# Attention and gated experts on eight cores: context chunk 0 and wk loaded first, value tiles around the turn of x, no second late value job

## Chip, cores and metric

The kernel runs on all 8 cores of one Trainium2 chip. Each core does one half of the rows (256 of 512) of one of the four batch entries and shares nothing with the others. The metric is the device time of one execution in microseconds, taken at the slowest core. The engines are TensorE (PE, its weight loads PEld), VectorE (DVE), ScalarE (ACT), GpSimd (POOL) and SyncE (SP), which issues every DMA.

## The reference

```
x = x + tanh(g_xattn) * attention(layernorm(x), ctx)      # 16 heads of 16, ctx of 1601 rows
  q = layernorm(x) @ wq + bq;  k = ctx @ wk + bk;  v = ctx @ wv + bv
  out = (softmax(q k^T / 4) v) @ wo + bo
x = x + tanh(g_ffn) * moe(layernorm(x))                   # 8 experts of 1024, all computed
  gates = entmax_1.5(x @ Wr + br), those under 1e-9 set to 0
  moe = sum over e of gates[e] * (relu(x @ W1[e] + b1[e]) @ W2[e] + b2[e])
```

D is 256, S per core 256, T 1601. All is fp32.

## The kernel before

The code is written engine by engine, and the order of each engine's instructions is the order of the calls; semaphores tie them together. Every fp32 operand of a large product is split into a high part (rounded by ScalarE or VectorE on the copy) and a low part (the rest, a subtraction on VectorE or POOL), and a product is three passes: high by high, and the two mixed ones.

The context comes transposed in four chunks of columns (402, 400, 400, 399 of 1601). The projections are jobs: `("k", m, c)` is one half m (128 columns of D) of the keys of chunk c (6 matmuls), `("v", n)` value tiles 2n and 2n+1 of 128 context rows each (12 matmuls; n = 6 is one tile of 65 rows), `("q",)` all of q, `("x",)` the turn (transposes) of the normalised x. Jobs go round a ring of PSUM banks 4 to 7; TensorE makes one (`project`), ScalarE copies it out with the bias (`evacuate`, semaphore `proj_read`, counted in the order of JOBS), and for keys, q and x VectorE makes the low part from the same bank (`low_part`, semaphore `low_made`, counted likewise). SyncE then stacks the high and low rows of keys and q of a group of two heads into `k_st` and `q_st` by DMA (`stack_k`, `stack_q`, `first_k`).

Attention goes by 8 groups of 2 heads. Ahead of a group's scores the maximum of each query row is taken from score units (`max_unit`, 8 a group: 2 row tiles by 4 chunks), read by VectorE (`maximum`, L721), and turned (`turn_max`) into rows of `q_st`, so that the exponent is taken without a shift. Units and jobs stand between each other by hand in TensorE's block. `pv_acc` is bank 7; the jobs of LATE_V are made after the scores of step 0 and 1 of the first group. `stay_warm` issues matmuls whose result nobody reads (78 at the start, 12 ahead of the first keys). The experts come after.

The order of the loads before is x, identity, chunk 0, wk, wq, columns (biases), chunk 1, wv, chunks 2 and 3:

```
JOBS = [("x",), ("k", 0, 0), ("k", 1, 0), ("q",), ("k", 0, 1), ("v", 0), ("v", 1), ("k", 0, 2), ("k", 0, 3),
        ("k", 1, 1), ("k", 1, 2), ("k", 1, 3), ("v", 2), ("v", 3), ("v", 4), ("v", 6), ("v", 5)]
LATE_V = {0: ("v", 6), 1: ("v", 5)}
```

## Time and profile before

| | before |
|---|---|
| median of 3 runs | 212.99 us (212.98 to 229.07) |
| profiled execution | 212.56 us |
| its span, slowest core (core 2) | 210.8 us |
| spans of the cores | 210.4 to 210.8 us |
| granted TensorE clock | 0.998 to 1.000 |
| busy: PE, DVE, ACT, POOL | 204.4, 165.6, 149.2, 37.7 us |

The span runs from the first to the last instruction of a core; the execution's time has 1.8 us more. Busy time of TensorE counts a matmul from its start to its modelled end, so neighbours overlap and the difference of starts is the pace.

### The profile page before, as it was taken

The numbers are of one execution on the slowest core, as the hardware profiler recorded it, in microseconds if no ns is written. First come the engines' busy times: TensorE is split into PE (matmuls) and PEld (weight loads), VectorE is DVE, ScalarE is ACT, GpSimd is POOL, SyncE is SP. The second block draws the span as 40 slices with busy tenths as digits, with TensorE's granted clock in tenths as the row PEclk, the third lists the DMA queues.
The fourth block names the chain that finished last, engine by engine and source line by source line (L and its number), as shares of the span: only waits on it lengthen the run. The fifth ranks groups of instructions, "written<-read, shape, count | busy, mean of one in ns | idle before, by whom it ended". The sixth has DMA issues, their size and how long they took to land.

```text
span 210.8 us, 4871 instructions; the slowest of 8 cores (210.4 to 210.8 us)
## 1 busy us (share of the span) xinstructions
PE 204.4 (97%) x1882; PEld 163.1 (77%) x1882; DVE 165.6 (79%) x329; ACT 149.2 (71%) x311; POOL 37.7 (18%) x57
## 2 busy tenths in 40 slices
PE   8999998999999999999999999999999999999993
PEld 8998876445554545544479999998999999999993
DVE  2596898889999899976854889887898788978552
ACT  2464425888889999898803978985888888888440
POOL 8127970000002350517001003100000000000000
PEclk9999999999999999999999999999999999999999
DMA  6973375739920006004100066655156655000001
GB/s 139 268 231 122 120 296 225 297 129 260 317 98 3 0 3 199 5 0 131 72 0 3 0 205 201 199 199 196 44 188 202 199 190 188 0 3 0 0 3 50
DMA packets 7079, 26.27 MB, mean 125 GB/s; under 512 B 1384, under 2 KB 3312, under 8 KB 5008
## 3 DMA queue, kind: packets, MB, share of 16 engines
q1 hardware_dynamic: 7056, 25.96, 37.8%
q8 instruction: 15, 0.25, 0.5%
q14 instruction: 8, 0.07, 0.1%
HBM read 19.98 MB, written 0.26 MB: 96 GB/s over the span
## 4 chain that ended last, share of the span: by engine, by line
PE 90%; ACT 5%; DVE 3%; issue 1%; DVEq 0%
PE psum L1274 22%; PE psum L1294 21%; PE psum L1197 13%; PE psum L1011 9%; PE psum L1073 7%; PE psum L1184 7%; PE psum L1004 5%; ACT prob L593 3%; DVE mx L721 1%; PE psum L1088 1%; ACT o_sb L583 1%; PE psum L1141 1%; PE psum L1103 1%; DVE divided L784 1%; PE psum L1324 1%
## 5 line engine op out<-in xcount | busy, mean ns | idle before, releaser
L721 DVE TENSOR_REDUCE mx<-psum 128x2 f32<-128x800 f32 (+2 forms) x64 | 61.5, 990 | 7.2 <-PE psum L1073 6.7
L593 ACT ACTIVATE prob<-psum 128x512 f32<-128x512 f32 (+1 forms) x112 | 57.3, 570 | 10.1 <-PE psum L1184 7.7
L838 DVE TENSOR_TENSOR w_lo<-w_raw,w_hi 128x512 fp32r<-128x512 f32 x56 | 38.5, 688 | 11.8 <-ACT w_hi L577 11.7
L577 ACT ACTIVATE w_hi<-w_raw 128x512 fp32r<-128x512 f32 x64 | 40.4, 631 | 0.0
L1294 PE MATMUL psum<-w_hi,h_hi 128*128 128x256 f32 x128 | 36.1, 282 | 0.0
L1294 PE MATMUL psum<-w_hi,h_lo 128*128 128x256 f32 x128 | 35.9, 281 | 0.0
L1294 PE MATMUL psum<-w_lo,h_hi 128*128 128x256 f32 x128 | 35.8, 280 | 0.0
L1197 PE MATMUL psum<-prob,v_sb 128*17 128x256 f32 (+1 forms) x416 | 35.1, 385 | 0.5
L1274 PE MATMUL psum<-xT_hi,w_hi 128*128 128x256 f32 x128 | 33.2, 281 | 0.0
L628 ACT ACTIVATE r_sb<-psum,cols_c 128x256 f32<-128x256 f32 x64 | 30.3, 473 | 4.2 <-PE psum L1274 3.0
L1274 PE MATMUL psum<-xT_hi,w_lo 128*128 128x256 f32 x128 | 32.9, 280 | 0.0
L858 DVE TENSOR_TENSOR h_lo<-r_sb,h_hi 128x256 fp32r<-128x256 f32 x64 | 26.9, 420 | 3.4 <-ACT r_sb L628 3.1
L1073 PE MATMUL psum<-k_st,q_st 64*128 64x400 f32 (+1 forms) x128 | 25.9, 410 | 0.5 <-DVE mx L721 0.4
L624 ACT ACTIVATE h_hi<-psum,cols_c 128x256 fp32r<-128x256 f32 x32 | 15.2, 476 | 15.0 <-PE psum L1274 14.9
L1274 PE MATMUL psum<-xT_lo,w_hi 128*128 128x256 f32 x128 | 25.4, 279 | 0.0
L1274 PEld LDWEIGHTS psum<-xT_hi,w_hi 128*128 128x128 f32 x128 | 24.1, 189 | 0.5 <-issue 0.5
L1184 PE MATMUL psum<-q_st,k_st 64*128 64x256 f32 (+1 forms) x208 | 24.1, 303 | 0.1
L1294 PEld LDWEIGHTS psum<-w_lo,h_hi 128*128 128x128 f32 x128 | 24.1, 188 | 0.0
L1294 PEld LDWEIGHTS psum<-w_hi,h_lo 128*128 128x128 f32 x128 | 24.1, 188 | 0.0
L1274 PEld LDWEIGHTS psum<-xT_hi,w_lo 128*128 128x128 f32 x128 | 24.1, 188 | 0.0
L1294 PEld LDWEIGHTS psum<-w_hi,h_hi 128*128 128x128 f32 x128 | 24.1, 188 | 0.0
L1073 PEld LDWEIGHTS psum<-k_st,q_st 64*128 64x128 f32 x128 | 11.7, 184 | 15.4 <-issue 10.7
(166 smaller groups left out, 272.7 us busy)
## 6 DMA issues: line engine op xcount, KB each, us to landing
w_raw<-in_W SPq DMA_DIRECT2D x16, 1024.0 KB, 5.3
k_st<-kp_hi SPq DMA_DIRECT2D x14, 200.2 KB, 2.3
k_st<-kp_lo SPq DMA_DIRECT2D x7, 200.2 KB, 2.3
ctx_raw<-in_ctxT SPq DMA_DIRECT2D x2, 400.0 KB, 7.9
q_st<-qp_hi SPq DMA_DIRECT2D x4, 128.0 KB, 2.2
ctx_raw<-in_ctxT SPq DMA_DIRECT2D x1, 402.0 KB, 6.1
ctx_raw<-in_ctxT SPq DMA_DIRECT2D x1, 399.0 KB, 9.3
k_st<-kp_hi SPq DMA_DIRECT2D x6, 50.0 KB, 1.9
```

Source lines behind the costliest of these rows:

```text
L577: eng.activation(dst, raw, ACT.Copy).then_inc(S_("we_hi"), 1)
L593: eng.activation(prob[gs % PR][0:r, 0:len(tiles), h, :], score_bank(gs, h)[0:r, 0:S * len(tiles)] .rearrange("p (n s) -> p n s", s=S), ACT ...
L628: eng.activation(r_sb[j % HR][:, :], bank[4 + j % 4][:, 0:S], ACT.Relu, bias=cols_c[:, B1 + j:B1 + j + 1]).then_inc(S_("relu_made"), 1)
L721: eng.tensor_reduce(mx2[:, g % 2, st, :, c], slot_of(item).rearrange("p (h t) -> p h t", h=HG)[:, :, 0:real_width(c)], AX.X, ALU.max).then ...
L838: eng.tensor_tensor(dst, raw, hi.bitcast(fp32), ALU.subtract).then_inc(S_("we_lo"), 1)
L858: eng.tensor_tensor(h_lo[j % HR][:, :], r_sb[j % HR][:, :], h_hi[j % HR][:, :].bitcast(fp32), ALU.subtract).then_inc(S_("h_split"), 1)
L1011: op = eng.matmul(out_ap, lhs(a, k), rhs(c, k), start=(n == 0 and clear), stop=(n == 3 * KT - 1), skip_group_check=True)
L1073: last = eng.matmul(slot_of(item)[:, 512 * h:512 * h + width(c)], q_st[rows, g, 128 * st:128 * st + 128], k_st[rows, g, chunk(c)], start=T ...
L1184: last = eng.matmul(score_bank(gs, h)[0:tile_rows(n), S * t:S * t + S], k_st[rows, g, n * TP:n * TP + tile_rows(n)], q_st[rows, g, :], sta ...
L1197: last = eng.matmul(pv_acc[o:o + VC, 0:S], v_sb[0:tile_rows(n), n, g * HG + h, :], prob[gs % PR][0:tile_rows(n), n % PAR, h, :], start=(n ...
L1274: last = eng.matmul(bank[4 + j % 4][:, 0:S], w1[e % 2][a][:, k, 128 * f:128 * f + 128], (xT_hi, xT_lo)[c][:, k, :], start=(n == 0), stop=( ...
L1294: last = eng.matmul(expert_out(e, i), (h_hi, h_lo)[a][j % HR][:, 128 * i:128 * i + 128], w2[e % 2][c][:, f, :], start=(f == 0 and (i == 0 ...
```

## The change

The loads are issued in another order: chunk 0, wk, x, wv, columns, identity, wq, chunks 1 to 3. Each job has a PSUM bank of its own in a table (JOB_BANK) in place of the ring, and waits for the job that had the bank before. The first keys stand ahead of the turn of x. The first value job (tiles 0 and 1) is written pass by pass around the turn of x (`first_values`), value tiles 2 and 3 stand before and after q, and value tiles 4 and 5 ahead of the first score unit in place of the second key chunk. q is two jobs, one a half; SyncE stacks the two copies of high rows of half 0 as soon as ScalarE has written them, and then the low ones. Tiles 10 and 11 (`("v", 5)`) are made before the turn of the first maxima, so that one late job is left. The low part of wq and that of chunk 2 go from VectorE to POOL, that of wv from POOL to VectorE; the high part of chunk 3 goes from VectorE to ScalarE. `project` waits by tile for the chunks that it reads. Fillers: 60 in place of 78, and 4 in place of 12 at two places.

```diff
@@ -170,12 +170,17 @@
-        JOBS = [("x",), ("k", 0, 0), ("k", 1, 0), ("q",), ("k", 0, 1), ("v", 0), ("v", 1), ("k", 0, 2), ("k", 0, 3),
-                ("k", 1, 1), ("k", 1, 2), ("k", 1, 3), ("v", 2), ("v", 3), ("v", 4), ("v", 6), ("v", 5)]
+        JOB_BANK = {("k", 0, 0): 4, ("k", 1, 0): 5, ("x",): 2, ("v", 0): 6, ("q", 0): 7, ("q", 1): 1, ("v", 1): 3,
+                    ("k", 0, 1): 4, ("v", 2): 5, ("k", 0, 2): 6, ("k", 0, 3): 7, ("k", 1, 1): 4, ("k", 1, 2): 5,
+                    ("k", 1, 3): 6, ("v", 3): 7, ("v", 4): 4, ("v", 5): 5, ("v", 6): 7}
+        JOBS = list(JOB_BANK)
         NJ = len(JOBS)
-        LATE_V = {0: ("v", 6), 1: ("v", 5)}
-        RING = 4
+        LATE_V = {0: ("v", 6)}
         job_at = {job: i for i, job in enumerate(JOBS)}
+
+        def same_bank_before(job):
+            users = [other for other in JOBS[:job_at[job]] if JOB_BANK[other] == JOB_BANK[job]]
+            return users[-1] if users else None
@@ -191,9 +196,8 @@
-        def stack_q(eng, m):
-            eng.wait_ge(S_("rows_set"), 1)
-            for j in range(NB):
+        def stack_q(eng, m, part):
+            for j in [j for j in range(NB) if QPARTS[j] == part]:
...
@@ -317,7 +319,7 @@
-        WARM_START, WARM_KEYS, WARM_COPY, WARM_TURN, WARM_NORM, WARM_SPLIT = 78, 12, 2, 4, 26, 4
+        WARM_START, WARM_KEYS, WARM_COPY, WARM_TURN, WARM_NORM, WARM_SPLIT = 60, 4, 2, 4, 26, 4
@@ -380,14 +382,14 @@
-                eng.dma_start(x_sb[:, :, :].rearrange("p i d -> p (i d)"), x).then_inc(S_("x_in"), 16)
-                eng.dma_start(ident[:, :], ident_in).then_inc(S_("ident_in"), 16)
                 load_chunk(0)
                 load_w("k", wk)
+                eng.dma_start(x_sb[:, :, :].rearrange("p i d -> p (i d)"), x).then_inc(S_("x_in"), 16)
+                load_w("v", wv)
+                eng.dma_start(cols_c[:, :], cols).then_inc(S_("cols_in"), 16)
+                eng.dma_start(ident[:, :], ident_in).then_inc(S_("ident_in"), 16)
                 load_w("q", wq)
-                eng.dma_start(cols_c[:, :], cols).then_inc(S_("cols_in"), 16)
                 load_chunk(1)
-                load_w("v", wv)
@@ -412,14 +414,18 @@
-                wait_low(eng, ("q",))
-                stack_q(eng, 0)
+                eng.wait_ge(S_("proj_read"), job_at["q", 0] + 1)
+                stack_q(eng, 0, 0)
+                wait_low(eng, ("q", 0))
+                stack_q(eng, 0, 1)
                 for c in range(1, NCH):
                     first_k_hi(c)
                     first_k_lo(c)
                 for g in range(1, GP):
                     stack_k(eng, g, 0, NCH, f"k_in{g}")
-                stack_q(eng, 1)
+                wait_low(eng, ("q", 1))
+                for part in range(2):
+                    stack_q(eng, 1, part)
@@ -469,7 +475,8 @@
-                weight_lo("v")
+                weight_lo("q")
+                ctx_lo(eng, 2)
...
@@ -539,24 +548,28 @@
...
                 ctx_hi(0)
                 weight_hi("k")
-                evacuate(("x",))
-                weight_hi("q")
+                weight_hi("v")
                 eng.wait_ge(S_("cols_in"), 16)
                 evacuate(("k", 0, 0))
-                weight_hi("v")
+                weight_hi("q")
                 evacuate(("k", 1, 0))
-                evacuate(("q",))
+                evacuate(("x",))
+                evacuate(("v", 0))
                 ctx_hi(2)
+                evacuate(("q", 0))
+                evacuate(("q", 1))
+                evacuate(("v", 1))
                 evacuate(("k", 0, 1))
-                evacuate(("v", 0))
-                evacuate(("v", 1))
+                ctx_hi(3)
+                evacuate(("v", 2))
...
@@ -675,31 +689,26 @@
-                def ctx_hi(c):
-                    eng.wait_ge(S_(f"ctx_in{c}"), 16)
-                    if c == NCH - 1:
-                        eng.wait_ge(S_("pad_made"), 1)
-                    eng.tensor_copy(cT_hi[:, :, chunk(c)], raw_chunk(c)).then_inc(S_(f"c_hi{c}"), 1)
-
+                def weight_lo(n):
+                    eng.wait_ge(S_(f"w{n}_hi"), 1)
+                    eng.tensor_tensor(w_lo[n][:, :, :], w_raw[n][:, :, :], w_hi[n][:, :, :].bitcast(fp32),
+                                      ALU.subtract).then_inc(S_(f"w{n}_split"), 1)
+
+                ctx_lo(eng, 0)
+                weight_lo("k")
                 eng.wait_ge(S_("x_in"), 16)
                 row_stats(0)
+                weight_lo("v")
                 normalise(0)
-                ctx_lo(eng, 0)
-                eng.wait_ge(S_("wk_hi"), 1)
-                eng.tensor_tensor(w_lo["k"][:, :, :], w_raw["k"][:, :, :], w_hi["k"][:, :, :].bitcast(fp32),
-                                  ALU.subtract).then_inc(S_("wk_split"), 1)
+                low_part(("k", 0, 0))
+                eng.wait_ge(S_("ctx_in1"), 16)
+                eng.tensor_copy(cT_hi[:, :, chunk(1)], raw_chunk(1)).then_inc(S_("c_hi1"), 1)
+                low_part(("k", 1, 0))
                 low_part(("x",))
-                eng.wait_ge(S_("wq_hi"), 1)
-                eng.tensor_tensor(w_lo["q"][:, :, :], w_raw["q"][:, :, :], w_hi["q"][:, :, :].bitcast(fp32),
-                                  ALU.subtract).then_inc(S_("wq_split"), 1)
-                ctx_hi(1)
                 ctx_lo(eng, 1)
-                low_part(("k", 0, 0))
-                low_part(("k", 1, 0))
-                low_part(("q",))
-                ctx_lo(eng, 2)
+                low_part(("q", 0))
+                low_part(("q", 1))
                 low_part(("k", 0, 1))
-                ctx_hi(3)
@@ -1013,15 +1022,13 @@
-                def project(job):
-                    at = job_at[job]
+                def project(job, tiles=None):
                     dst = ring_bank(job)
-                    if job in LATE_V.values():
-                        eng.wait_ge(S_("proj_read"), at)
-                    elif at >= RING:
-                        eng.wait_ge(S_("proj_read"), at - RING + 1)
-                        if at >= RING and JOBS[at - RING] in low_at:
-                            wait_low(eng, JOBS[at - RING])
+                    other = same_bank_before(job)
+                    if other:
+                        eng.wait_ge(S_("proj_read"), job_at[other] + 1)
+                        if other in low_at:
+                            wait_low(eng, other)
...
@@ -1145,30 +1155,54 @@
+                def first_values(*parts):
+
+                    for n, t in parts:
+                        a, b = ((0, 0), (1, 0), (0, 1))[n]
+                        eng.wait_ge(S_("wv_split" if b else "wv_hi"), 1)
+                        if a:
+                            eng.wait_ge(S_("c_lo0"), 1)
+                        for k in range(KT):
+                            last = eng.matmul(ring_bank(("v", 0))[:, D * t:D * t + D],
+                                              (cT_hi, cT_lo)[a][:, k, TP * t:TP * t + TP],
+                                              (w_hi, w_lo)[b]["v"][:, k, :], start=(n == 0 and t == 0 and k == 0),
+                                              stop=(n == 2 and k == KT - 1), skip_group_check=True)
+                    return last
+
+                first_keys()
+                stay_warm(WARM_KEYS, bank[0], warm_bf[:, :])
+                first_values((0, 0), (0, 1))
+                first_values((1, 0), (1, 1))
+                first_values((2, 0))
                 project(("x",))
+                first_values((2, 1)).then_inc(S_("proj_made"), 1)
+                project(("v", 1), (2,))
                 stay_warm(WARM_KEYS, bank[0], warm_bf[:, :])
-                first_keys()
-                project(("q",))
+                project(("q", 0))
+                project(("q", 1))
+                project(("v", 1), (3,))
                 project(("k", 0, 1))
-                project(("v", 0))
-                project(("v", 1))
-                project(("k", 0, 2))
+                project(("v", 2))
+                wait_low(eng, ("x",))
+                wait_low(eng, ("q", 1))
+                eng.wait_ge(S_("proj_read"), job_at["v", 1] + 1)
                 unit_at(0, 0)
                 unit_at(0, 1)
+                project(("k", 0, 2))
                 project(("k", 0, 3))
                 unit_at(0, 2)
                 project(("k", 1, 1))
                 unit_at(0, 3)
                 project(("k", 1, 2))
+                unit_at(0, 4)
                 project(("k", 1, 3))
-                unit_at(0, 4)
                 unit_at(0, 5)
-                project(("v", 2))
+                project(("v", 3))
                 unit_at(0, 6)
-                project(("v", 3))
+                project(("v", 4))
                 unit_at(0, 7)
                 unit_at(1, 0)
-                project(("v", 4))
+                project(("v", 5))
                 unit_at(1, 1)
                 turn_max(0)
                 unit_at(1, 2)
```

TensorE at the start, before (bank numbers left out; `cT` is the context, `warm_bf` the fillers, `ident,xn` the turn of x):

```order
L1004 MATMUL psum<-warm_bf 128x128 [waits warm_set]
L1004 MATMUL psum<-warm_bf 128x128 x77
L1037 MATMUL psum<-ident,xn 128x128 [waits xn_made,ident_in]
L1037 MATMUL psum<-ident,xn 128x128
L1037 MATMUL psum<-ident,xn 128x128 [waits xn_made]
L1037 MATMUL psum<-ident,xn 128x128
L1004 MATMUL psum<-warm_bf 128x128 x12
L1141 MATMUL psum<-cT_hi,wk_hi 128x402 [waits wk_hi,c_hi0]
...
L1141 MATMUL psum<-cT_lo,wk_hi 128x402 [waits c_lo0]
...
L1141 MATMUL psum<-cT_hi,wk_lo 128x402 [waits wk_split]
```

and with the change:

```order
L1013 MATMUL psum<-warm_bf 128x128 [waits warm_set]
L1013 MATMUL psum<-warm_bf 128x128 x59
L1151 MATMUL psum<-cT_hi,wk_hi 128x402 [waits wk_hi,c_hi0]
...
L1151 MATMUL psum<-cT_lo,wk_hi 128x402 [waits c_lo0]
...
L1151 MATMUL psum<-cT_hi,wk_lo 128x402 [waits wk_split]
...
L1013 MATMUL psum<-warm_bf 128x128 x4
L1166 MATMUL psum<-wv_hi,cT_hi 128x256 [waits wv_hi]
...
L1166 MATMUL psum<-wv_lo,cT_hi 128x256 [waits wv_split]
L1166 MATMUL psum<-wv_lo,cT_hi 128x256
L1044 MATMUL psum<-ident,xn 128x128 [waits xn_made,ident_in]
...
L1166 MATMUL psum<-wv_lo,cT_hi 128x256 [waits wv_split]
...
L1013 MATMUL psum<-warm_bf 128x128 x4
L1020 MATMUL psum<-xT_hi,wq_hi 128x256 [waits low_made,wq_split]
```

The keys stand first, the passes of the first value tiles on both sides of the turn of x, and q after four more fillers.

VectorE up to the low part of the first q, before:

```order
L643 BN_STATS stats<-x_sb 128x6 [waits x_in]
...
L655 TENSOR_SCALAR xn<-x_sb,mv,rstd 128x256 [waits rstd_made]
L655 TENSOR_SCALAR xn<-x_sb,mv,rstd 128x256
L290 TENSOR_TENSOR cT_lo<-ctx_raw,cT_hi 128x2x402 [waits c_hi0]
L689 TENSOR_TENSOR wk_lo<-wk_raw,wk_hi 128x512 [waits wk_hi]
L662 TENSOR_TENSOR xT_lo<-psum,xT_hi 128x512 [waits proj_read]
L693 TENSOR_TENSOR wq_lo<-wq_raw,wq_hi 128x512 [waits wq_hi]
L682 CAST cT_hi<-ctx_raw 128x2x400 [waits ctx_in1]
L290 TENSOR_TENSOR cT_lo<-ctx_raw,cT_hi 128x2x400 [waits c_hi1]
L672 SCALAR_TENSOR_TENSOR kp_lo<-psum,cols_c,kp_hi 128x402 [waits proj_read] x2
L672 SCALAR_TENSOR_TENSOR qp_lo<-psum,cols_c,qp_hi 128x256 [waits proj_read]
```

and with the change:

```order
L694 TENSOR_TENSOR wk_lo<-wk_raw,wk_hi 128x512 [waits wk_hi]
L656 BN_STATS stats<-x_sb 128x6 [waits x_in]
...
L663 TENSOR_SCALAR vpe<-mv 128x2 [waits stats_made]
L694 TENSOR_TENSOR wv_lo<-wv_raw,wv_hi 128x512 [waits wv_hi]
L668 TENSOR_SCALAR xn<-x_sb,mv,rstd 128x256 [waits rstd_made]
L668 TENSOR_SCALAR xn<-x_sb,mv,rstd 128x256
L686 SCALAR_TENSOR_TENSOR kp_lo<-psum,cols_c,kp_hi 128x402 [waits proj_read]
L705 CAST cT_hi<-ctx_raw 128x2x400 [waits ctx_in1]
L686 SCALAR_TENSOR_TENSOR kp_lo<-psum,cols_c,kp_hi 128x402 [waits proj_read]
L675 TENSOR_TENSOR xT_lo<-psum,xT_hi 128x512 [waits proj_read]
L292 TENSOR_TENSOR cT_lo<-ctx_raw,cT_hi 128x2x400 [waits c_hi1]
L686 SCALAR_TENSOR_TENSOR qp_lo<-psum,cols_c,qp_hi 128x256 [waits proj_read] x2
```

The low part of x stands behind the low parts of both keys of chunk 0 and the copy of chunk 1; the low part of wv stands between the statistics and the normalised rows.

ScalarE, before:

```order
L519 ACTIVATE cT_hi<-ctx_raw 128x2x402 [waits ctx_in0]
L515 ACTIVATE wk_hi<-wk_raw 128x512 [waits wk_in]
L527 ACTIVATE xT_hi<-psum 128x512 [waits proj_made]
L515 ACTIVATE wq_hi<-wq_raw 128x512 [waits wq_in]
L544 ACTIVATE kp_hi<-psum,cols_c 128x402 [waits proj_made,cols_in]
L515 ACTIVATE wv_hi<-wv_raw 128x512 [waits wv_in]
L544 ACTIVATE kp_hi<-psum,cols_c 128x402 [waits proj_made]
L544 ACTIVATE qp_hi<-psum,cols_c 128x256 [waits proj_made]
L544 ACTIVATE qp_hi<-psum,cols_c 128x256
L519 ACTIVATE cT_hi<-ctx_raw 128x2x400 [waits ctx_in2]
L544 ACTIVATE kp_hi<-psum,cols_c 128x400 [waits proj_made]
L533 ACTIVATE v_sb<-psum 128x32x16 [waits v_init,proj_made] x2
```

and with the change:

```order
L522 ACTIVATE wv_hi<-wv_raw 128x512 [waits wv_in]
L554 ACTIVATE kp_hi<-psum,cols_c 128x402 [waits proj_made,cols_in]
L522 ACTIVATE wq_hi<-wq_raw 128x512 [waits wq_in]
L554 ACTIVATE kp_hi<-psum,cols_c 128x402 [waits proj_made]
L536 ACTIVATE xT_hi<-psum 128x512 [waits proj_made]
L542 ACTIVATE v_sb<-psum 128x32x16 [waits v_init,proj_made]
L528 ACTIVATE cT_hi<-ctx_raw 128x2x400 [waits ctx_in2]
L554 ACTIVATE qp_hi<-psum,cols_c 128x256 [waits proj_made] x2
L542 ACTIVATE v_sb<-psum 128x32x16 [waits v_init,proj_made]
L554 ACTIVATE kp_hi<-psum,cols_c 128x400 [waits proj_made]
L528 ACTIVATE cT_hi<-ctx_raw 128x2x400 [waits pad_made,ctx_in3]
```

q's copies stand behind the high part of chunk 2, and the high part of chunk 3 behind the first key of chunk 1.

## Rows read from the trace of the kernel before

**Rows 1.** The page, chain that ended last: shares of the span by engine.

```profile
PE 90%; ACT 5%; DVE 3%; issue 1%; DVEq 0%
```

**Rows 2.** Chain in order of time, 0 to 40 us: start, us, engine, tile, line, instructions.

```profile
0.99 7.15 PE psum L1004 x78
...
8.58 0.67 PE psum L1004 x12
...
9.29 2.45 PE psum L1141 x12
...
19.12 1.29 PE psum L1011 x6
...
25.41 1.62 PE psum L1011 x12
...
31.06 1.82 DVE mx L721 x2
...
35.40 1.67 PE psum L1011 x12
...
37.10 0.61 ACT v_sb L533
```

**Rows 3.** DMA: KB, us to landing of x, chunk 0, wk, wq, chunk 1, wv, chunk 2.

```profile
x_sb<-in_x SPq DMA_DIRECT2D x1, 256.0 KB, 3.4
...
ctx_raw<-in_ctxT SPq DMA_DIRECT2D x1, 402.0 KB, 6.1
...
wk_raw<-in_wk SPq DMA_DIRECT2D x1, 256.0 KB, 6.2
...
wq_raw<-in_wq SPq DMA_DIRECT2D x1, 256.0 KB, 6.7
...
ctx_raw<-in_ctxT SPq DMA_DIRECT2D x1, 400.0 KB, 7.0
...
wv_raw<-in_wv SPq DMA_DIRECT2D x1, 256.0 KB, 7.4
...
ctx_raw<-in_ctxT SPq DMA_DIRECT2D x1, 400.0 KB, 8.8
```

**Rows 4.** Timeline of SyncE's issues: start, us, destination and source.

```profile
0.74 0.39 SPq L383 DMA_DIRECT2D x_sb<-in_x  x1
...
4.03 0.43 SPq L370 DMA_DIRECT2D wv_raw<-in_wv  x1
...
16.28 0.60 SPq L197 DMA_DIRECT2D q_st<-qp_hi  x1
```

**Rows 5.** Timeline of VectorE before the first maximum.

```profile
6.32 0.74 DVE L655 TENSOR_SCALAR xn<-x_sb,mv,rstd 128x256 f32<-128x256 f32 x2 [0.89 <-POOL rstd L464]
...
10.17 0.69 DVE L662 TENSOR_TENSOR xT_lo<-psum,xT_hi 128x512 fp32r<-128x512 f32 x1
...
11.38 0.57 DVE L682 CAST cT_hi<-ctx_raw 128x800 fp32r<-128x800 f32 x1
...
11.98 0.99 DVE L290 TENSOR_TENSOR cT_lo<-ctx_raw,cT_hi 128x800 fp32r<-128x800 f32 x1
...
12.89 1.18 DVE L672 SCALAR_TENSOR_TENSOR kp_lo<-psum,cols_c,kp_hi 128x402 fp32r<-128x402 f32 x2
```

**Rows 6.** Timeline of ScalarE: high parts of chunk 0 and wk.

```profile
7.75 0.88 ACT L519 ACTIVATE cT_hi<-ctx_raw 128x804 fp32r<-128x804 f32 x1 [5.73 <-DMA ctx_raw<-in_ctxT]
8.53 0.61 ACT L515 ACTIVATE wk_hi<-wk_raw 128x512 fp32r<-128x512 f32 x1
```

**Rows 7.** Timeline of GpSimd (POOL): low parts of wv and chunk 3.

```profile
12.67 1.46 POOL L468 TENSOR_TENSOR wv_lo<-wv_raw,wv_hi 128x512 fp32r<-128x512 f32 x1 [6.39 <-ACT wv_hi L515]
17.00 1.75 POOL L290 TENSOR_TENSOR cT_lo<-ctx_raw,cT_hi 128x800 fp32r<-128x800 f32 x1 [2.87 <-DVE cT_hi L682]
```

**Rows 8.** Timeline of TensorE's weight loads: the first score unit.

```profile
18.49 0.30 PEld L1073 LDWEIGHTS psum<-k_st,q_st 64*128 64x128 f32 x4 [0.27 <-DMA q_st<-qp_hi]
```

**Rows 9.** Busy us of PE, PEld, DVE, ACT, POOL between the reads of two turns.

```profile
33.20:42.70 9.50, 9.43 (x94) 6.09 (x94) 8.03 (x12) 7.21 (x14) 0.40 (x2) 1.00 0.70 280
```

35 lines of the change are left out of this document (20 added, 15 removed).

## The prediction

> **What bounds the kernel now.** I read the page first: TensorE carries 90% of the chain of waits [rows 1]. So a change at the start pays only as far as it lets TensorE reach the same point of its program earlier, or takes idle time from it. The chain in order of time [rows 2] gives TensorE's start: 78 filler matmuls from 0.99 us for 7.15 us, the transposes of x and 12 fillers, and at 9.29 the first real projection, keys of chunk 0, 2.45 us for 12 matmuls. In these rows a key job of 6 matmuls takes 1.29 with its gaps, a value job of 12 matmuls 1.62. The DMA rows [rows 3] give what each load took from issue to landing; the loads are issued 0.47 apart, the first at 0.74 and the eighth at 4.03 [rows 4]. So x lands at 0.74 + 3.4 = 4.1 us, chunk 0 at 7.8, wk at 8.3, wq at 9.3, chunk 1 at 10.6, wv at 11.4, chunk 2 at 13.3. The first score unit starts at 18.49, after 0.27 of waiting for q_st [rows 8]. That start, called T below, is the mark by which I cost the change.
>
> The profiled execution took 212.56 us for a span of 210.8, 0.43 under the median of 212.99 (of three runs two are at 212.98 and 212.99). I make the sum against the profiled execution and lay the difference on the median.
>
> **What T is worth.** Ahead of T, after the change, stand chunk 0's keys, q, one key job (chunk 1) and three value jobs; before there were two key jobs and two value jobs. So at T 1.62 - 1.29 = 0.33 more work is done. Behind T the value job of tiles 10 and 11 leaves the first attention group (1.67 [rows 2]) and stands before the turn; as TensorE is the bound on both sides this by itself moves nothing, but the wait for ScalarE's copy of it (chain piece at 37.10, of which about 0.1 is TensorE's idle time) goes. 18 fewer fillers at the start, and 8 in two places for 12 in one, matter only through the time at which real work starts. The gain is then 18.49 - T + 0.33 + 0.1 = 18.92 - T.
>
> **When the loads land.** New order: chunk 0, wk, x, wv, columns, identity, wq, chunk 1; from chunk 2 on the same bytes stand ahead as before, so chunk 2 stays at 13.3. Landing by bytes queued up to and including the load (in KB): wk 658, x 914, wv 1170, wq 1525, chunk 1 1925. Before, the queue had landed 256 KB at 4.1, 722 at 7.8, 978 at 8.3, 1234 at 9.3, 1669 at 10.6, 1925 at 11.4. Late end, read off between these: chunk 0 at 5.3, wk 7.2, x 8.2, wv 9.1, wq 10.2, chunk 1 11.4. Early end: the first 256 KB at 4.1 and the rest at the pace of wk to wv (947 KB in 3.05 us, 310 KB per us): wk 5.4, x 6.2, wv 7.1, wq 8.3, chunk 1 9.5. The slow stretch between 4.1 and 7.8 can be tied to the bytes of chunk 0 or to the time, which no row decides; I take the middle: wk 6.3, x 7.2, wv 8.1, wq 9.2, chunk 1 10.5.
>
> **First keys.** ScalarE's high part of chunk 0 takes 0.88 and that of wk 0.61 [rows 6]; TensorE starts about 0.12 after. First keys: 6.3 + 0.61 + 0.12 = 7.0 (ends 6.1 and 7.9) against 9.29. The 60 fillers end by 8.14 - 18 x 0.056 = 7.1 at the latest, with 0.056 from 12 fillers in 0.67 [rows 2]. Keys are done at 9.5. The head start is 2.2 us, but not all of it lasts.
>
> **The turn of x.** x now lands 3.1 us later. From landing to both normalised tiles it was 7.06 - 4.1 = 2.9 [rows 5]; the new low part of wv on VectorE falls into the gap where VectorE waits for the deviation, and adds up to 0.3: xn at 10.4. Meanwhile TensorE has 4 fillers (0.25), and four value passes (8 matmuls, 1.0, and half of the third pair, 0.25): to 11.0, so the turn is hidden, 0.45, to 11.45; then the rest of v tiles 0 and 1 (0.25), tile 2 (0.75) and 4 fillers (0.2): 12.65.
>
> **What holds q.** VectorE now runs, in this order, after xn: low of key 0 (0.6), the copy of chunk 1 (0.57), low of key 1 (0.6), low of x (0.69) [rows 5]: 10.4 + 2.5 = 12.9, and q starts at 13.0, 0.35 later than TensorE could. At the late end xn is there at 11.4 and x's low part at 13.8, so q at 13.9. From q on TensorE needs q 1.5, tile 3 0.75, one key job 1.2, one value job 1.5, together 4.95: T = 17.95, late 18.85.
>
> **What holds q_st.** The first unit also needs the three copies of q's half 0. ScalarE has the high part of chunk 2 ahead of q's copy-out: it can't begin before 13.3 and takes 0.88, so q's high rows are there at 14.2 + 0.45 = 14.65 even where q was made earlier. SyncE issues three copies 0.63 apart, the third at 15.9, and the third took from 16.28 to 18.49 = 2.2 before [rows 4, 8]: T = 18.1 at least, and 18.75 at the late end. Middle of both: **T = 18.4**, gain 18.92 - 18.4 = 0.5 us before what is lost behind T.
>
> **Behind T.** Moved past POOL: the low parts of wq and of chunk 2. POOL took 1.46 for wv's and 1.75 for chunk 3's [rows 7]. Chunk 2: from 14.2 to 16.0, needed after T. Chunk 3: its high part now runs on ScalarE behind key chunk 1 (made at about 16.5, copied by 17.3), then 0.88 and 1.75: ready at 19.9; its first user starts at T + 0.56 + 1.2 = 20.2. Hidden, with 0.3 to spare; without it TensorE would wait one for one. POOL's clearing of rows runs 1.5 later, used from 25 us on, so costs nothing. From the read of the first group's turn to that of the next, VectorE (the third number with its count) is busy 8.0 of 9.5 us and TensorE (the first) 9.4 [rows 9]. The value job stands before the turn now, so the turn comes about 1.3 later than T alone says, and this stretch has to shrink by 1.7, to 7.8, to make it good; VectorE's own 8.0 doesn't let it. The loss is 0 where TensorE has other work between the turn and the scores that need it, and 0.5 where VectorE's waits of 0.1 to 0.2 stay as well; I take 0.1.
>
> **Rules of the skill against rows.** POOL's low part of wv took 1.46 for 512 elements, where 1.75 x 512/800 is 1.12; it began at 12.67 while VectorE's low part of chunk 1 ran until 12.97 [rows 5, 7]. The Trainium skill (SBUF — State Buffer, Who interferes with whom) says the port pair that VectorE and GpSimd share is an exclusive lock, taken by a VectorE operation with two SBUF inputs or in a two-port mode, and the second one blocks fully. The trace agrees (0.30 of waiting, 0.34 too long). It is rival 1.
>
> **Rivals.**
> 1. *x's low part later still, slower.* The copy of chunk 1 (0.57 for 800 elements against 0.99 for the subtraction, so in a faster mode) meets POOL's low part of wq, and POOL's deviation meets VectorE's low part of wv. Price: POOL's 1.12 in front of the copy is 0.5 to 0.7, the deviation behind 0.69 up to 0.6. With the late landings T = 18.85 + 0.6 = 19.45, 0.5 slower: 213.5. It decides when T passes 18.92. For it: VectorE's row of four operations has no slack. Against: it needs late landings also.
> 2. *Head start kept.* If chunk 2 lands by 12 and the loads at the early end, first keys are at 6.1, and the 10.6 us of work up to the unit (2.45 + 0.25 + 1.5 + 0.45 + 0.75 + 0.2 + 4.95) with 0.6 of waits put T at 17.3: 1.6 faster, 211.4. The Trainium skill (DMA: Bandwidth & Descriptors, Anatomy of one DMA) gives about 2.0 us plus bytes at 436 GB/s for a GpSimd-issued load; an estimate from it would land wk at 0.74 + 2.0 + 1.5 = 4.3. By that rule this rival would be the forecast. Against it: x alone took 3.4 and chunk 0 6.1.
> 3. *The gain is given back.* VectorE's 8.0 us of the first group and POOL's late low part of chunk 3 (0.3 to spare, and POOL's time can grow by the 0.34 above) take all of T's 0.5: 213.0.
> 4. *Clock.* Between the last filler (6 to 7.1) and late keys (7.9) TensorE idles. If it then runs at 1.2 GHz, chunk 0's 12 matmuls of 402 columns take 12 x 0.17 = 2.0 more: 214.3. No row shows it; the granted clock is 1.00 throughout.
>
> **Numbers.** Forecast 0.5 - 0.1 = 0.4 faster, 212.99 - 0.4 = 212.6, chance 0.42. Rival 1 0.2, rival 2 0.2, rival 3 0.14, rival 4 0.04. The range takes in rivals 1 to 3 and leaves out the ends: 211.3 to 213.6. 2% is 4.3 us, about what a measurement of this kernel can tell from no change; none of the cases reaches it, so within 2% has 0.96, faster 0.03 and slower 0.01.
>
> **What would show it.** First keys at 7.0; x's low part ending at 12.9 and q behind it; SyncE's third q copy at 15.9; the first unit at 18.4; the next key jobs without a wait for POOL; one late value job in attention. Wrong if chunk 0 and wk land together near 7.5 or before 5, if the first unit is not held by q_st or q, or if the turn waits longer than 0.6 for a maximum.

## The result, and the profile after

The kernel before took 212.99 us (median of 4 runs), the changed one 214.94; the ratio is 1.0086 with a 95% interval of 1.0063 to 1.0109, so the change made it slower by 1.8 us where I had forecast 0.4 faster. One execution of each kernel ran in a slower state of the chip (229.07 and 228.87 us), and the ratio leaves both out. 214.94 lies 1.3 above the range. The profiled execution took 214.81. Its span view, the slowest core last (before, all eight lay between 210.4 and 210.8):

```profile
core 0: 211.1 us, clock 0.997
core 1: 211.2 us, clock 0.998
...
core 3: 212.2 us, clock 1.000
...
core 5: 212.9 us, clock 0.991
```

The page, chain that ended last and granted clock; TensorE's share of the chain was 90% [rows 1]:

```profile
PEclk9988999999999999999999999999999999999999
PE 84%; ACT 5%; DVE 4%; DMA 3%; SPq 1%; issue 1%; DVEq 0%
```

**The start came somewhat earlier than forecast.** Timeline of ScalarE and TensorE on core 5, the slowest: the high parts of chunk 0 and wk at 4.90 and 5.68 (7.75 and 8.53 in [rows 6]), the first keys at 6.43 where I had 7.0 (6.43 to 7.13 on the eight cores).

```profile
4.90 0.88 ACT L528 ACTIVATE cT_hi<-ctx_raw 128x804 fp32r<-128x804 f32 x1 [2.88 <-DMA ctx_raw<-in_ctxT]
5.68 0.61 ACT L522 ACTIVATE wk_hi<-wk_raw 128x512 fp32r<-128x512 f32 x1
6.43 0.98 PE L1151 MATMUL psum<-cT_hi,wk_hi 128*128 128x402 f32 x4 [0.38 <-ACT wk_hi L522]
```

**Then 2.9 us of head start turn into 2.0 us of delay**, on TensorE between 11.9 and 20.5. The same core's timeline:

```profile
11.89 0.40 PE L1013 MATMUL psum<-warm_bf 128*128 128x128 bf16 x4
14.06 0.36 PE L1020 MATMUL psum<-xT_hi,wq_hi 128*128 128x256 f32 x1 [1.77 <-DVE xT_lo L675]
14.25 0.28 PE L1020 MATMUL psum<-xT_lo,wq_hi 128*128 128x256 f32 x1
14.37 0.29 PE L1020 MATMUL psum<-xT_hi,wq_lo 128*128 128x256 f32 x1
...
15.11 0.41 PE L1020 MATMUL psum<-xT_hi,wq_hi 128*128 128x256 f32 x1
15.32 0.41 PE L1020 MATMUL psum<-xT_lo,wq_hi 128*128 128x256 f32 x1
...
20.53 0.64 PE L1083 MATMUL psum<-k_st,q_st 64*128 64x402 f32 x4
```

Two things stand here. TensorE waits 1.77 for x's low part, where I had 0.35. And behind that wait matmuls of 256 columns follow each other at 0.21 instead of 0.12. The busy times by window (PE, PEld, DVE, ACT, POOL, then the granted clock) say why: 0.50, the 1.2 GHz level, for 3.4 us, and 2.4 GHz again behind it. Some 16 matmuls, each 0.09 later than at 0.12, are 1.4 us. The other seven cores waited 1.31 to 1.70 at this place and kept a mean clock of 0.997 or more.

```profile
14.50:17.90 3.40, 3.40 (x18) 3.26 (x17) 2.70 (x3) 0.95 (x2) 0.97 (x1) 0.50 0.29 100
17.90:20.50 2.60, 2.60 (x19) 2.50 (x18) 0.63 (x1) 1.88 (x3) 0.00 (x0) 1.00 0.22 75
```

The first unit (T) starts at 18.16 to 18.52 on the eight cores before, and at 18.79 to 20.53 after. From T to the end of the span it is 191.9 to 192.4 us on the cores before and 192.1 to 192.5 after, so a core's end follows its T nearly one for one, and the slowest of eight sets the time.

**What holds x's low part** is seen in VectorE's and GpSimd's timelines, core 5:

```profile
11.41 1.36 DVE L705 CAST cT_hi<-ctx_raw 128x800 fp32r<-128x800 f32 x1 [0.33 <-DMA ctx_raw<-in_ctxT]
...
13.24 0.68 DVE L675 TENSOR_TENSOR xT_lo<-psum,xT_hi 128x512 fp32r<-128x512 f32 x1
13.84 2.48 DVE L292 TENSOR_TENSOR cT_lo<-ctx_raw,cT_hi 128x800 fp32r<-128x800 f32 x1
...
11.05 1.28 POOL L474 TENSOR_TENSOR wq_lo<-wq_raw,wq_hi 128x512 fp32r<-128x512 f32 x1 [1.64 <-ACT wq_hi L522]
13.72 1.75 POOL L292 TENSOR_TENSOR cT_lo<-ctx_raw,cT_hi 128x800 fp32r<-128x800 f32 x1 [1.39 <-ACT cT_hi L528]
```

The copy of chunk 1 (the high part that VectorE makes) takes 1.36 for the 0.57 of [rows 5] and ends just behind GpSimd's low part of wq; the low part of chunk 1 takes 2.48 for 0.99, and GpSimd's low part of chunk 2 had begun 0.12 ahead of it. The first makes q late, the second value tile 3 behind q: TensorE waits 0.61 for it on the slowest core of a second execution (the first repeat under Experiments).

The eight cores do not all tell this story. The copy took 0.78 to 1.45 on seven of them. On core 4 it took 0.58, as chunk 1 landed only at 12.26, and q started at 14.12 for the late load alone. The second meeting stretched VectorE's low part on cores 3 and 5 only. On cores 6 and 7 T was 19.77 and 19.72 because the first unit waited 1.10 and 0.98 for the third copy of q.

**Behind T** the busy times of the two stretches from the first unit to the turn and on to the next turn are, before (core 5) and in that second execution of the change (core 1, whose T of 18.42 is hardly late):

```profile
18.25:31.89 13.64, 13.11 (x82) 10.33 (x81) 11.75 (x18) 5.49 (x11) 11.80 (x12) 1.00 0.45 176
31.89:42.00 10.11, 9.64 (x93) 6.13 (x93) 8.82 (x14) 6.75 (x13) 0.40 (x2) 1.00 0.68 271
```

```profile
18.42:33.62 15.20, 14.69 (x87) 11.34 (x87) 12.21 (x18) 5.94 (x12) 13.15 (x12) 1.00 0.47 178
33.62:42.36 8.74, 8.11 (x81) 4.67 (x81) 8.66 (x14) 6.14 (x12) 0.40 (x2) 1.00 0.71 285
```

The turn comes 1.56 later counted from T and the second stretch is 1.37 shorter: 23.75 and 23.94 in all. The forecast had 1.3 and 1.7. Most of the 1.56 lies at the beginning, where two key jobs now stand between the first units and the third: 3.0 us from T to the third unit (core 0 of the first execution), for 1.86 before (cores 0 and 5).

### The profile page after: what moved, and what is told of

Read it like the earlier page. It is cut to its first block, busy times and chain, and to the rows that moved or that the text cites. A ratio compares the mean times of both kernels' runs of the same rounds, so it can differ in the third digit from the quotient of the medians.

```text
span 212.9 us, 4830 instructions; the slowest of 8 cores (211.1 to 212.9 us)
## 1 busy us (share of the span) xinstructions
PE 204.4 (96%) x1860; PEld 162.4 (76%) x1860; DVE 166.7 (78%) x327; ACT 150.5 (71%) x312; POOL 39.2 (18%) x58
## 4 chain that ended last, share of the span: by engine, by line
PE 84%; ACT 5%; DVE 4%; DMA 3%; SPq 1%; issue 1%; DVEq 0%
PE psum L1308 21%; PE psum L1328 21%; PE psum L1231 13%; PE psum L1020 8%; PE psum L1083 7%; PE psum L1218 7%; ACT prob L606 4%; DMA ctx_raw<-in_ctxT 3%; PE psum L1013 2%; DVE mx L730 1%; PE psum L1098 1%; ACT o_sb L596 1%; PE psum L1113 1%; DVE cT_hi L705 1%; SPq L372 1%
## 5 line engine op out<-in xcount | busy, mean ns | idle before, releaser
L847 DVE TENSOR_TENSOR w_lo<-w_raw,w_hi 128x512 fp32r<-128x512 f32 x56 | 38.4, 686 | 12.0 <-ACT w_hi L590 11.9
L637 ACT ACTIVATE h_hi<-psum,cols_c 128x256 fp32r<-128x256 f32 x32 | 15.3, 477 | 14.9 <-PE psum L1308 14.9
L1083 PEld LDWEIGHTS psum<-k_st,q_st 64*128 64x128 f32 x128 | 11.8, 184 | 15.5 <-issue 10.7
```

The costliest lines, as they stand in the source:

```text
L847: eng.tensor_tensor(dst, raw, hi.bitcast(fp32), ALU.subtract).then_inc(S_("we_lo"), 1)
L1083: last = eng.matmul(slot_of(item)[:, 512 * h:512 * h + width(c)], q_st[rows, g, 128 * st:128 * st + 128], k_st[rows, g, chunk(c)], start=T ...
```

## Experiments

Each ran in five rounds beside the kernel before, on one chip for the kernels of one group; T is given as the range over the eight cores of the profiled execution. Theory: VectorE's and GpSimd's operations on SBUF shut each other out, and the wait that follows lowers TensorE's clock. Rivals: x lands too late; ScalarE's order or the DMA queues hold q; the loss lies behind T.

**First four**, before 213.03.

> The change itself again, as the base of the next three on the same chip. Expected 1.5 to 2.2 us over the kernel before, first score unit between 18.8 and 20.5 us by core, and on one or two cores of most executions a stretch after the wait for x's low part in which 256-column matmuls follow each other at 0.21 us in place of 0.12.

Measured: 214.43, ratio 1.0072 (1.0049 to 1.0095). T 18.4 to 20.4. Four of 48 core executions show a mean clock under 0.995, all in the runs of 214.4 and more; before has none in 72 there.

*Fillers across the wait:*

```diff
                 project(("v", 1), (2,))
-                stay_warm(WARM_KEYS, bank[0], warm_bf[:, :])
+                stay_warm(34, bank[0], warm_bf[:, :])
```

> The change with 34 fillers in place of 4 between value tile 2 and q (30 x 0.056 = 1.7 us, which fill the 1.3 to 1.8 us in which TensorE waits for the low part of x). Theory (the wait lets the clock of single cores fall, and the slowest core sets the time): q starts when it did (13.7 to 14.4), no core shows 0.21 us spacing behind it, mean clocks are 0.997 or more, and the time falls by 0.8 to 1.2 us to about 0.8 over the kernel before. Rival (all of the loss is the wait itself): within 0.3 us of the change.

Measured: 214.17, 1.0055 (1.0041 to 1.0069). No core under 0.997, but T still 18.6 to 20.3. The median is 0.26 lower than the change's, and the two intervals overlap. The run is no clean measure of the clock: on the slowest core, 6, the fillers (2.07 us) themselves held q until 15.16, where x's low part was ready at 14.16. What it shows is that most of the loss is there with the clock up.

*x's low part first on VectorE*:

```diff
                 low_part(("k", 0, 0))
+                low_part(("x",))
                 eng.wait_ge(S_("ctx_in1"), 16)
                 eng.tensor_copy(cT_hi[:, :, chunk(1)], ...)
                 low_part(("k", 1, 0))
-                low_part(("x",))
```

> The change with VectorE making the low part of x ahead of the high part of chunk 1 and of the low part of the second key. Theory (q waits in VectorE's row, behind the copy of chunk 1 that waits for its load and for GpSimd): x's low part ends near 12.6 instead of 13.9, q starts at 12.7, and TensorE's wait shrinks from 1.3-1.8 to about 0.5 us; but chunk 1's low part comes as late as before or later (16.3), so value tile 3 behind q waits, and q's low rows too: first score unit 0 to 0.5 us earlier, time 0.3 to 1.2 us under the change. Rival (q_st's copies alone set the first unit): q earlier by 1.2, first unit unchanged, time unchanged unless the clock stays up.

Measured: 214.50, 1.0079 (1.0054 to 1.0103). q starts 1 us earlier, at 12.5 to 12.9, and nothing is gained: T 18.2 to 20.0. Two of the three latest cores (5 at 20.03 and 0 at 19.19) are those on which chunk 1's low part met GpSimd's of chunk 2; the third (core 1, 19.49) waited 1.40 for the third copy of q. VectorE, core 5:

```profile
12.24 0.57 DVE L707 CAST cT_hi<-ctx_raw 128x800 fp32r<-128x800 f32 x1
...
13.27 2.53 DVE L293 TENSOR_TENSOR cT_lo<-ctx_raw,cT_hi 128x800 fp32r<-128x800 f32 x1
```

So q's start alone is not it: the second meeting makes late cores without the first.

*Chunk 1's high part on ScalarE and not on VectorE; ScalarE's copy takes 0.86:*

```diff
                 evacuate(("x",))
+                ctx_hi(1)
                 evacuate(("v", 0))
...
-                eng.wait_ge(S_("ctx_in1"), 16)
-                eng.tensor_copy(cT_hi[:, :, chunk(1)], ...)
```

> The change with the high part of chunk 1 made by ScalarE behind the copy-out of x, in place of VectorE. It takes away the place where VectorE's copy and GpSimd's low part of wq meet (1.0 to 1.4 us in place of 0.57) and the one where chunk 1's low part meets GpSimd's low part of chunk 2 (2.5 us in place of 0.99). Theory (the meeting of VectorE and GpSimd is the main loss): x's low part ends near 12.9, chunk 1's low part near 14.0 in 1.0 us, q starts at 13.0, first score unit at 18.2 to 18.5, time within 0.3 us of the kernel before, 1.5 us under the change. Rival (it is only the late load of chunk 1): chunk 1's low part still takes over 2 us or the first unit stays after 19.

Measured: 213.37, 1.0023 (1.0009 to 1.0036): 1.06 of the 1.40 us that the change loses on this chip come back. The edit also takes 0.57 of work from VectorE, so this is not the price of the meetings alone. The low part of chunk 1 takes 0.99 on all cores, as it now starts at 12.4 to 13.05, ahead of GpSimd's. T 18.2 to 18.8. The next limit is the third copy of q; TensorE, core 2:

```profile
18.78 0.45 PE L1082 MATMUL psum<-k_st,q_st 64*128 64x402 f32 x2 [1.22 <-DMA q_st<-qp_lo]
```

**Second four**, before 212.85.

*q copied out ahead of chunk 2's high part on ScalarE*, on top of the last edit:

```diff
-                ctx_hi(2)
                 evacuate(("q", 0))
                 evacuate(("q", 1))
+                ctx_hi(2)
```

> The change with chunk 1's high part on ScalarE (as in e3_hi1_on_scalar) and, new, ScalarE copies q's two halves out ahead of chunk 2's high part. In e3 the first unit waited 1.22 us for the third copy of q, which SyncE issued at 15.3 to 16.4 since ScalarE's q copy stood behind chunk 2's high part (landing at 13.7). Theory A (the q copies bound T, the start of the first unit): the high copy of q's half 0 ends near 13.6 instead of 14.9, SyncE's third copy goes at 14.7 to 15.2, the unit no longer waits for it, and T comes from TensorE's own work at 17.6 to 18.0; time 212.5 to 212.8, at or under the kernel before. Rival B (TensorE's own work, or chunk 2's later high part, binds as well): T stays at 18.2 to 18.6, with the wait now for a copy of v or for chunk 2's parts; time 213.2 to 213.5.

Measured: 213.75, 1.0028 (1.0007 to 1.0048), T 18.5 to 20.3. Theory A fell: on six cores q's high copies are issued from 14.0 to 14.5 as meant, but the third copy was issued at 15.2 or 15.3 and landed 3.3 or more later, or was issued only at 16.2 to 16.7. And cores 3 and 5, the two latest, show a third collision, x's normalisation against GpSimd's low part of wq (core 3, VectorE, then GpSimd):

```profile
10.47 1.83 DVE L669 TENSOR_SCALAR xn<-x_sb,mv,rstd 128x256 f32<-128x256 f32 x2 [0.60 <-POOL rstd L470]
...
10.55 1.27 POOL L474 TENSOR_TENSOR wq_lo<-wq_raw,wq_hi 128x512 fp32r<-128x512 f32 x1
```

*GpSimd in turn*, on the change: nothing is removed, GpSimd's work only comes later:

```diff
+                eng.wait_ge(S_("c_hi1"), 1)
                 weight_lo("q")
+                eng.wait_ge(S_("c_lo1"), 1)
                 ctx_lo(eng, 2)
```

> The change, and nothing else but two waits on GpSimd: its low part of wq starts only behind VectorE's copy of chunk 1, its low part of chunk 2 only behind VectorE's low part of chunk 1. No work is removed; GpSimd's work comes later. Theory A (the two engines keep each other from SBUF where they overlap, which made the copy 1.36 us instead of 0.57 and the low part of chunk 1 2.48 instead of 0.99): the copy takes 0.57 to 0.60 and the low part 0.98 on all eight cores, whatever their loads did; x's low part ends about 0.5 to 0.8 earlier, but q now also waits for GpSimd's low part of wq (end near 12.0 to 12.5 plus 1.2, so q at 13.2 to 13.6); no core has T over 19.5 through tile 3 of v; time 213.6 to 214.1, 0.4 to 0.9 under the change of this chip. Rival B (the long times come from something else, as the loads that land at that time): copy and low part stay long on the same kind of cores, time 214.4 or more, since GpSimd's work is only later.

Measured: 213.60, 1.0027 (1.0004 to 1.0049), T 18.2 to 19.5. This is the cleanest test of the theory: with two waits added and no work removed, 1.0 to 1.3 of the 1.5 to 1.8 us come back (by the ratios, as the change did not run on this chip). VectorE's copy takes 0.56 to 0.58 on all eight cores, the low part 1.11 to 1.15; the latest cores, 0 and 5, now wait 0.97 and 1.34 for the third copy of q. VectorE and GpSimd, core 5:

```profile
11.01 0.57 DVE L707 CAST cT_hi<-ctx_raw 128x800 fp32r<-128x800 f32 x1
...
12.64 1.15 DVE L292 TENSOR_TENSOR cT_lo<-ctx_raw,cT_hi 128x800 fp32r<-128x800 f32 x1
...
11.65 1.28 POOL L474 TENSOR_TENSOR wq_lo<-wq_raw,wq_hi 128x512 fp32r<-128x512 f32 x1 [2.04 <-DVE cT_hi L707]
```

The 0.98 that I expected became 1.15 since GpSimd's low part of wq still ran to 12.93. The Trainium skill (SBUF — State Buffer, Who interferes with whom) says that whichever of the two engines issues first keeps the shared port pair for its whole instruction; the runs agree wherever VectorE reads SBUF (1.36, 1.83, 2.48 behind GpSimd, 0.57, 0.74, 0.99 alone). Beside the same GpSimd operation VectorE's low parts of the keys, which read PSUM and SBUF, kept their 0.63.

*x loaded first again*, on the change:

```diff
+                eng.dma_start(x_sb[:, :, :]..., x)
                 load_chunk(0)
                 load_w("k", wk)
-                eng.dma_start(x_sb[:, :, :]..., x)
```

> The change with x loaded ahead of chunk 0 and wk, as before the change. Theory A (x's late load is not what holds q, but chunk 1's copy on VectorE and its overlap with GpSimd are): x lands near 4.1 and its tiles are ready by 8 to 9, but VectorE's queue still has chunk 1's copy (landing near 10.5) ahead of x's low part, so q starts at 13 to 14 as in the change; first keys come 0.5 to 1 later, at 7.0 to 7.5; time within 0.4 of the change, 214.0 to 214.6. Rival B (the late x is the cause): x's low part ends 1 to 2 us earlier, q at 12 to 12.5, T at 18.0 to 18.4 and the time at 212.9 to 213.3.

Measured: 215.80, 1.0116 (1.0090 to 1.0142), slower than both theories had it. q starts at 13.7 to 16.0, so the late x was not what held it: with x first its normalisation begins at 10.1 to 11.7, no earlier than the 9.5 to 10.2 of the change, as on VectorE the low parts of chunk 0 and wk stand ahead of x's statistics. And chunk 0 and wk land later and TensorE idles 1.89 between its fillers and the keys, after which the clock is 0.53 for 3.6 us. TensorE of core 6, and its windows:

```profile
8.40 1.48 PE L1151 MATMUL psum<-cT_hi,wk_hi 128*128 128x402 f32 x4 [1.89 <-ACT wk_hi L522]
```

```profile
5.00:8.40 3.40, 1.51 (x25) 1.36 (x23) 0.63 (x1) 1.39 (x2) 0.00 (x0) 1.00 0.92 268
8.40:12.00 3.60, 3.60 (x11) 3.56 (x12) 2.93 (x9) 0.63 (x1) 1.01 (x1) 0.53 1.02 289
```

That is rival 4 of the prediction at the place that I had named, with 3.6 us for the keys instead of 2.45, 1.15 more where I had 2.0. In the change itself no profiled core shows it. Nor does each long wait bring it: core 2 of this run waited 2.00 there and ran its keys at full clock.

*Value job 5 just ahead of the turn*, on top of e4:

```diff
-                project(("v", 5))
                 unit_at(1, 1)
+                project(("v", 5))
                 turn_max(0)
```

> e4_q_before_c2 with one more move: value job 5 of the first attention group is made on TensorE just ahead of the first turn of maxima instead of one place earlier, so that it fills the 0.52 us in which TensorE waits there for VectorE's maximum (seen in both kernels). Theory A: that wait goes to under 0.1 and nothing else grows, time 0.3 to 0.5 under e4_q_before_c2. Rival B (VectorE sets the pace of the whole first group): its maxima now end no earlier, the idle time of TensorE moves ahead of an earlier unit or behind the turn, and the time is within 0.1 of e4_q_before_c2.

Measured: 213.55, 1.0018 (0.9998 to 1.0038). Theory A fell: from T to the second turn it is 23.86 as in e4 on every core; the 0.52 of idle time ahead of the turn became 0.90 ahead of the unit before it. So VectorE's last maxima end this stretch. They do not pace all of it: on core 1 of the first repeat VectorE itself waits 0.69, 0.47 and 0.46 for TensorE ahead of the three maxima before those.

**Third four**, on a chip that ran both kernels at a mean clock of 0.96 to 0.98 (before: 217.46), so their ratios are read beside each other alone. The change itself was not run there.

*GpSimd behind the normalisation*, on top of e4:

```diff
                 inverse_deviation(0)
+                eng.wait_ge(S_("xn_made"), ST)
                 weight_lo("q")
```

> e4_q_before_c2 with one wait added: GpSimd's low part of wq starts only when VectorE has normalised both tiles of x. In e4 the core that ended last (core 3, span 212.3) had its two normalisations of x take 1.83 us instead of 0.74 while GpSimd's low part of wq ran from 10.55 to 11.82, and its first unit at 20.26; the other cores had it at 18.5 to 19.6. Theory A (the overlap of these two engines in SBUF makes the late core): the normalisations take 0.74 on all eight cores, GpSimd's low part runs beside VectorE's low parts of the keys instead, which read PSUM, and ends by 12.2, before q needs it; the latest first unit falls from 20.3 to at most 19.3, no core is over 211.6, time 212.9 to 213.3 against 213.75 for e4. Rival B (the latest core is made by late landings, not by the overlap): the spread of the first unit over the cores stays over 1.5 us and the time is 213.5 to 213.9.

Measured: 217.11, 0.9989 (0.9966 to 1.0012). T 17.5 to 18.9, and the normalisations take 0.73 or 0.74 on all eight cores.

*Value job 5 late again*, on the change (its bank is that of value job 6):

```diff
-        LATE_V = {0: ("v", 6)}
+        LATE_V = {0: ("v", 6), 1: ("v", 5)}
...
-                project(("v", 5))
                 unit_at(1, 1)
```

> The change with its second part undone: value job 5 (tiles 10 and 11) is made in the first attention group again, behind the scores of step 1, into the bank that value job 6 used. All of the new start is kept. Theory A (VectorE's maxima set the pace from the first unit to the end of the first group, so where the value job stands is worth nothing): from the first unit to the turn of the first group 13.6 instead of 15.1 us, from there to the next turn 10.1 instead of 8.7, the two together 23.7 to 23.9 as in both kernels, and the time within 0.3 of the change, 214.1 to 214.7. Rival B (making it ahead of the turn costs TensorE time on the path): the two together shrink by 0.5 or more and the time is 213.5 to 213.9. Rival C (it gained something, as the sum had it: 0.1 of a wait): time 214.5 to 214.9.

Measured: 221.67, 1.0196 (1.0172 to 1.0221): all three expectations missed, the wrong way. From T to the turn nothing shrinks (15.19 on core 1); TensorE waits instead, and behind the turn the job costs its full time, again with the lower clock. TensorE, core 1, and windows:

```profile
31.95 0.45 PE L1083 MATMUL psum<-k_st,q_st 64*128 64x402 f32 x2 [0.90 <-DVE mx L730]
33.55 0.41 PE L1098 MATMUL psum<-ident_r,mpad 128*128 128x128 f32 x2 [1.15 <-DVE mx L730]
```

```profile
36.00:38.00 2.00, 2.00 (x11) 1.50 (x10) 1.84 (x2) 1.33 (x5) 0.00 (x0) 0.50 0.75 301
```

*Both of these together.*

> e8_gpsimd_after_xn and e9_v5_late together: chunk 1's high part on ScalarE, q copied out ahead of chunk 2, GpSimd behind the normalisation, value job 5 late again. What is left of the change is the order of the loads and the new start. Theory A: as e8, the first unit on the latest core at 18.4 to 19.3, time 212.9 to 213.3, no better than before, because the copies of q into their places land at 18.0 to 18.5 at the earliest while chunk 3 and the later loads pass through the same queues (both kernels have the first unit at 18.2 or later on nearly all cores). Rival B (the head start comes through once the collisions are gone): latest first unit under 18.2, time 212.2 to 212.7, faster than before.

Measured: 219.78, 1.0108 (1.0075 to 1.0142), 2.7 over e8, with the same T of 17.9 to 18.9. Cores 1 and 3, hardly touched by the clock in this stretch, take 25.5 from T to the second turn where e8 takes 23.9 on four of its cores: 1.6, one value job. From the turn to the next they take 10.10, as the kernel before does; it is the stretch ahead of the turn, 15.4, that did not shrink. That the rest of the 2.7 goes with the clock is argued, not shown.

*The second part of the change alone, in the kernel before*, which had value job 4 in that place:

```diff
-        LATE_V = {0: ("v", 6), 1: ("v", 5)}
+        LATE_V = {0: ("v", 6)}
...
                 unit_at(0, 7)
+                project(("v", 4))
                 unit_at(1, 0)
-                project(("v", 4))
+                project(("v", 5))
```

> The kernel before with the second part of the change alone: value job 5 is made ahead of the turn (value jobs 4 and 5 each one place earlier or new among the units, then the last two units), value job 6 alone stays in the first group. Nothing of the start is touched, so the first unit stays at 18.2 to 18.5. Theory A (VectorE sets the pace of this stretch): turn to next turn shrinks from 10.1 to 8.7, first unit to turn grows by 1.4, their sum stays within 0.2 of 23.73, time within 0.3 of before. Rival B (the extra job ahead of the turn is on TensorE's path): the sum grows by 0.5 or more, time 213.4 or more, and this part would be the loss of the change. Rival C (as my sum had it): 0.1 faster.

Measured: 217.89, 1.0008 (0.9984 to 1.0032). At full clock (cores 4 and 5) 23.9 from T to the second turn, against 23.75. So this part of the change is worth nothing in the old order, and a value job in the new one, where one key job more stands behind T and the last units wait for VectorE.

**Last four**, before 212.81.

> The change itself, for comparison on the same chip with the next three, since the last four kernels ran on a chip whose kernel before took 217.46. Expected on a chip with the kernel before at 213: 214.2 to 214.9, slowest core's first unit at 19.7 to 20.5.

Measured: 214.61, 1.0076 (1.0051 to 1.0101), T 18.4 to 20.8. Core 4 shows the other meeting within this run: GpSimd's low part of wq was earlier, and met the normalisation instead of the copy.

```profile
10.19 1.76 DVE L668 TENSOR_SCALAR xn<-x_sb,mv,rstd 128x256 f32<-128x256 f32 x2 [0.60 <-POOL rstd L470]
...
12.42 0.56 DVE L705 CAST cT_hi<-ctx_raw 128x800 fp32r<-128x800 f32 x1
...
10.53 1.28 POOL L474 TENSOR_TENSOR wq_lo<-wq_raw,wq_hi 128x512 fp32r<-128x512 f32 x1 [0.37 <-ACT wq_hi L522]
```

> The same kernel as e8_gpsimd_after_xn, which ran on a chip with a lower clock throughout (0.96 to 0.98 in both kernels) and there had its first units at 17.5 to 18.9 and a ratio of 0.9989 to before. Theory A (the overlap of GpSimd's low part of wq with VectorE's work on SBUF tiles makes the late cores of the change): latest first unit at most 19.0, time 212.8 to 213.2, level with before and 1.3 or more under the change. Rival B (late landings make them): some core at 19.5 or later, time 213.5 or more.

Measured: 213.26, 1.0025 (1.0001 to 1.0049); T 17.8 to 18.3 on all eight cores, 0.2 to 0.4 earlier than before; the profiled execution was the fastest of the twelve (212.81), so the others need not look so. VectorE and GpSimd, core 5: 0.73 for the normalisation, and two low parts that read PSUM, 0.63 each, beside GpSimd.

```profile
9.48 0.73 DVE L670 TENSOR_SCALAR xn<-x_sb,mv,rstd 128x256 f32<-128x256 f32 x2
10.13 1.27 DVE L688 SCALAR_TENSOR_TENSOR kp_lo<-psum,cols_c,kp_hi 128x402 fp32r<-128x402 f32 x2
...
10.39 1.29 POOL L474 TENSOR_TENSOR wq_lo<-wq_raw,wq_hi 128x512 fp32r<-128x512 f32 x1 [1.00 <-ACT wq_hi L523]
```

*wo loaded behind group 0's key copies*, on top of it, and alone in the kernel before:

```diff
-                load_w("o", wo)
...
                     first_k_lo(c)
+                load_w("o", wo)
```

> e8_gpsimd_after_xn with the load of wo (256 KB) issued behind all copies of group 0's keys instead of at 7.7 us; it is used by ScalarE only at about 30. In e4 and e8 SyncE's copies of q's high rows took 1.25 to 2.1 instead of 1.2 to issue and the last copy landed 2.2 to 3.3 after its issue, while the DMA engines were busy 0.57 to 0.9 of the time from 13 to 16. Theory A (loads still in the queues hold the copies of q): the three copies are issued 0.6 apart on all cores, the last lands 2.2 after its issue, the first unit starts at 17.3 to 18.2 on all cores and the time is 212.0 to 212.6, under before. Rival B (256 KB less ahead changes nothing, since chunk 3 is still there, or TensorE's copy of v holds the unit instead): first unit at 18.2 to 19.0, time 212.8 to 213.2.

> The kernel before with only the load of wo moved behind group 0's key copies. Before, q's copies are issued from 14.8 to 16.6 and the first unit waited 0.27 for the last of them at 18.49. Theory A: q's copies were held by SyncE's order and not by the loads, as they are issued 0.6 apart; the first unit gains 0 to 0.25 (the 0.27 of waiting at most), time within 0.3 of before. Rival B (the loads slow the copies in this kernel too): the first unit gains more than its 0.27, which can't be, as TensorE's own work then binds; time still at most 0.3 under before.

Measured: 213.23, 1.0008 (0.9992 to 1.0023), T 17.8 to 18.8; and 212.76, 0.9996 (0.9975 to 1.0017). The third copy was still issued at 15.5 to 16.4: the load of wo is not what holds it. The interval overlaps that of e12, so whether it gains anything stays open. No version tried is faster than the kernel before beyond its interval.

## Why the prediction was wrong

- **First keys, x and its turn: right to about 0.6.** On core 5 the keys began at 6.43 for 7.0, x landed at 7.2 as forecast, and its turn began at 10.50 for 11.0.
- **Landings of wq and chunk 1: about 1 late.** On core 5 wq landed at 10.3 for 9.2 and chunk 1 at 11.4 for 10.5, at the late ends of the forecast; VectorE waited for chunk 1 on seven of the eight cores.
- **"What holds q" failed.** It had the copy of chunk 1 at 0.57, x's low part ending at 12.9 and TensorE waiting 0.35; on the slowest core the copy took 1.36, the low part ended at 13.92 and TensorE waited 1.77. Of these 1.4 too much, 0.8 is the copy behind GpSimd and 0.4 the chunk, for which VectorE waited until 11.41 where I had the copy begin at 11.0; TensorE was ready 0.35 earlier than forecast, and a little came back in the operations behind the copy. The 0.8 is rival 1's mechanism, which I gave 0.2 and a price of 0.5 to 0.7. The 0.57 is a price for a free GpSimd, and I used it in the forecast although the change moves two low parts to GpSimd. Late landings, which I had named as the argument against rival 1, are not needed for it: on core 3 of the first execution and cores 0 and 3 of c1 the copy began without a wait for its load and took 1.45, 1.18 and 1.25, since GpSimd's low part of wq waits for ScalarE's high part of wq and so comes at about the same time. And GpSimd's operation was mis-sized: the low part of a weight takes 1.28 where VectorE does not hold it up (e5, e12) and not 1.12, so the 1.46 of [rows 7] was some 0.18 too long and not 0.34.
- **"Moved past POOL: chunk 2 from 14.2 to 16.0, needed after T" failed.** The time was near (13.72 to 15.47), but I costed it by who needs its result, not by whom it shuts out: the low part of chunk 1, up to 1.5 later, then value tile 3. e2 shows that it makes late cores by itself.
- **The clock was costed at the wrong place.** Rival 4 had it at the first keys, with 0.04. It came behind the wait for q, 1.4 us on the core that shows it (four of 48 core executions in c0); e6 shows the place that I had named.
- **T was a number of one core.** The time is that of the slowest of eight; T's spread over the cores went from 0.36 to 1.7, with the meetings, the landings and the third copy of q all in it, and the maximum takes it all. In the change the mean span over the cores is 211.5 against 210.6 before, the slowest 212.7 against 211.15 (means over the runs of the last four).
- **"q_st" came second.** The third copy was issued at 16.4 to 17.4, not at 15.9, since q was late, and the first unit waited for it 0.2 to 1.1 on six of the eight cores; with the collisions away it bounds T at about 18 (e3, e12), so the head start of 2.2 could not have come through much better than my 18.4 had it. Rival 2 is out.
- **The gain behind T did not show.** 0.33 for work ahead of T and 0.1 for the late job were credited, and a loss of 0.1 taken off; measured from T to the second turn is 0.19 more instead. TensorE's busy time in it is 22.75 and 22.80, though it holds a value job less and a key job more; where the 0.33 went is not shown. This is rival 3 in kind, in another stretch, the last maxima of VectorE ahead of the turn (e7, e9).

Summed up: forecast -0.4, measured +1.8 (ratio 1.0086; 1.0072 and 1.0076 in the repeats). Keeping GpSimd out of VectorE's way gives back 1.0 to 1.3 of it (e5, by ratio); the versions that move VectorE's copy to ScalarE give back 1.1 and 1.35 (c0 to e3, c1 to e12). The clock is part of this, and its share alone is not measured. Of the 0.5 by which e12 stays above before, some 0.2 lies in the slowest span and 0.3 outside it: the executions before take 1.8 over their slowest span, those of e12 2.15. What the 0.3 is stays open.

## What to carry to other kernels

Before an operation is moved to GpSimd, lay its interval over VectorE's timeline and price every SBUF-reading VectorE operation that it can meet at GpSimd's remaining time, not only the users of its result; then let each meeting slide by the spread of the landings, and take the slowest core. A wait that opens on TensorE ahead of dense work can cost twice, once as itself and once at the lower clock behind it, as on one of the eight cores here. What an operation moved between two stretches is worth depends on which of them has idle time for it: the same value job was worth nothing in one order and 1.6 us in the other.

## What the runs showed of the hardware

- After TensorE had waited 1.77 us for q the granted clock was 0.50 (the 1.2 GHz level) for 3.4 us; after 1.89 at the keys 0.53 for 3.6; after waits of 0.90, 1.15 and 0.40 ahead of and at the turn 0.50 from 36 to 38 (e9, core 1). Such waits do not always bring it: 1.70 for q left a mean clock of 1.000 (first execution, core 6), 2.00 at the keys as well (e6, core 2), and behind waits of 0.91, 1.16 and 0.40 it was 1.00 in e11 (core 1). With waits of about 0.3 for q (e12) the mean clock stayed at 1.000 on the profiled cores.
- One GpSimd low part of 512 elements (1.28 us) lengthened VectorE's copy of 0.57 to as much as 1.45 and its normalisation of 0.74 to as much as 1.83, and left low parts that read PSUM as they were (0.63).
- The copies of q, 128 KB each, landed 2.2 us after their issue, or 3.3 and more, and issuing two took 1.2 us or up to 2.3, on different cores of one execution (e4).
